# A quantised feed-forward stage whose work is dealt out anew over VectorE, ScalarE and GpSimd

### What does this kernel compute?

```python
def _act_fake_quant(x, clip_factor):
    scale = jax.nn.sigmoid(clip_factor) * jnp.max(jnp.abs(x)) / QMAX      # QMAX = 127
    return jnp.clip(_ste_round(x / scale), -QMAX - 1.0, QMAX) * scale
def _weight_fake_quant(w):
    scale = jnp.max(jnp.abs(w), axis=1, keepdims=True) / QMAX
    return jnp.clip(_ste_round(w / scale), -QMAX - 1.0, QMAX) * scale
xq = _act_fake_quant(x, clip_x[0])
gate = jnp.einsum('bsh,ih->bsi', xq, _weight_fake_quant(w_gate))          # I = 704
up = jnp.einsum('bsh,ih->bsi', xq, _weight_fake_quant(w_up))
h = _act_fake_quant(jax.nn.silu(gate) * up, clip_down[0])
return jnp.einsum('bsi,hi->bsh', h, _weight_fake_quant(w_down))
...
x = x + _L0_ffn_ref(_layernorm(x, axis=-1), ...)
```

### Which lines change?

The norm is computed by ACT as rstd * x - mean * rstd. Clipping is done after the cast, on bf16, in place of on float32 before it; weights are rounded without a clip. Turns of the weights stand between the turns of the token chunks, and DVE keeps them. In the gate loop ACT copies and scales up for every second block and Pool multiplies it by Silu; DVE does the other half. Maxima of H are taken over three blocks at once. PSUM banks and SG buffers go from three to four, rounding of y runs inside the loop, three of eight rounds of H are made by ACT, DVE adds into X, and the loops are written out.

Of the diff, the added lines are shown, less some of the waits and small operations; the lines removed stand in the kernel above.

```diff
+    SG = Zc[:].rearrange("p u t d -> p (u t d)").rearrange("p (u t) -> p u t", t=CH)
...
+    for j in range(J0):
+        for kk in range(KD):
+            jobs.append(("wint", j + 1, ru[0:rows(j), j, kk * P:(kk + 1) * P], wuq[:, kk, j * P:j * P + rows(j)]))
...
+            jobs.append(("wint", J0 + c + 1, rd[:, c, j * P:j * P + rows(j)], wdq[0:rows(j), j, c * P:(c + 1) * P]))
+    for j in range(J0):
+        for kk in range(KD):
+            jobs.append(("padded", j + 2, rg[0:rows(j), j, kk * P:(kk + 1) * P], wgq[:, kk, j * P:j * P + rows(j)]))
...
+    JC = NJ // (NCH - 2)
+    by_act = (2, 4, 6)
+    dve_rounds = lambda n: sum(i not in by_act for i in range(n))
+    NM = NCH * J0
+    on_dve = lambda m: m % J0 % 2 == 1
+    dve_items = lambda m: sum(on_dve(i) for i in range(m))
...
         def _(pool):
...
+            pool.wait_ge(s["diag"], 2)
+            for j in range(J0):
+                w = rg[0:rows(j), j, :]
+                pool.tensor_scalar(w, w, wr[0:rows(j), j:j + 1], MAGIC, ALU.mult, ALU.add).then_inc(s["padded"], 1)
+            pool.wait_ge(s["maxed"], NCH + 1)
+            pool.partition_all_reduce(sc[:, 5:6], sc[:, 4:5], P, RMAX).then_inc(s["allmax"], 1)
+            for m in range(NM):
+                if not on_dve(m):
+                    i, j = divmod(m, J0)
+                    pool.wait_ge(s["upc"], m + 1 - dve_items(m + 1))
+                    h = H[:, j, i * CH:(i + 1) * CH]
+                    pool.tensor_tensor(h, h, SG[:, m % 4, :], ALU.mult).then_inc(s["prod"], 1)
+            pool.wait_ge(s["maxed"], 3 * NCH + 2)
+            pool.partition_all_reduce(sc[:, 9:10], sc[:, 8:9], P, RMAX).then_inc(s["allmax"], 1)
...
         def _(dve):
...
+            def offsets(b):
+                sl = slice(b * TB, (b + 1) * TB)
...
+                dve.scalar_tensor_tensor(nmr[:, sl], k.mean[:, sl], -1.0, k.rstd[:, sl], ALU.mult, ALU.mult)\
+                    .then_inc(s["nmr"], 1)
...
+                if b:
+                    offsets(b - 1)
...
+            offsets(B - 1)
+            def y_max(n):
+                dve.wait_ge(s["yt"], n + 1)
+                dve.tensor_reduce(ymax[:, n:n + 1], yT[:, :, n * CH:(n + 1) * CH], AX.XY, ALU.max,
+                                  apply_absolute_value=True).then_inc(s["maxed"], 1)
...
+            for j in range(J0):
+                w = ru[0:rows(j), j, :]
+                dve.tensor_scalar(w, w, wr[0:rows(j), J0 + j:J0 + j + 1], MAGIC, ALU.mult, ALU.add).then_inc(s["wint"], 1)
+            for c in range(2):
+                w = rd[:, c, :]
+                dve.tensor_scalar(w, w, wr[:, 2 * J0 + c:2 * J0 + c + 1], MAGIC, ALU.mult, ALU.add)\
+                    .then_inc(s["wint"], 1)
...
+                for j in range((n - 2) * JC, (n - 1) * JC) if n >= 2 else []:
...
+                    dve.wait_ge(s["wturned"], j + 1)
+                    dve.tensor_scalar(dst, bank[4 + j % 3][0:m, 0:w], -MAGIC, None, ALU.add).then_inc(s["wkept"], 1)
+                y_max(n)
...
+            def round_x(n):
+                t = yT[:, :, n * CH:(n + 1) * CH]
+                dve.tensor_scalar(t, t, sc[:, 7:8], MAGIC, ALU.mult, ALU.add).then_inc(s["rounded"], 1)
+            def clip_x(n):
+                dve.wait_ge(s["cast"], n + 1)
+                t = xq[:, :, n * CH:(n + 1) * CH]
+                dve.tensor_scalar(t, t, QMAX, -QMAX - 1.0, ALU.min, ALU.max).then_inc(s["clipped"], 1)
+            def product(m):
+                i, j = divmod(m, J0)
+                dve.wait_ge(s["silu"], m + 1)
+                dve.scalar_tensor_tensor(H[:, j, i * CH:(i + 1) * CH], bank[4 + m % 4][:], cs[:, J0 + j:J0 + j + 1],
+                                         SG[:, m % 4, :], ALU.mult, ALU.mult).then_inc(s["up"], 1)
+            def h_max(g):
+                m = (g + 1) * J0 // 2
+                i, half = divmod(g, 2)
+                dve.wait_ge(s["up"], dve_items(m))
+                dve.wait_ge(s["prod"], m - dve_items(m))
+                j = half * J0 // 2
+                dve.tensor_reduce(hmax[:, g:g + 1], H[:, j:j + J0 // 2, i * CH:(i + 1) * CH], AX.XY, ALU.max,
+                                  apply_absolute_value=True).then_inc(s["maxed"], 1)
+            round_x(0)
+            round_x(1)
...
+            clip_x(0)
...
+            clip_x(1)
+            for m in range(NM):
+                i, j = divmod(m, J0)
+                if on_dve(m):
+                    product(m)
+                if j == 0 and i + 2 < NCH:
+                    round_x(i + 2)
+                if j == 2 and i:
+                    h_max(2 * i - 1)
+                if j == 4 and i + 2 < NCH:
+                    clip_x(i + 2)
+                if j == 5:
+                    h_max(2 * i)
+            h_max(2 * NCH - 1)
...
+            def round_h(n):
+                t = H[:, :, n * CH:(n + 1) * CH]
+                dve.tensor_scalar(t, t, sc[:, 11:12], MAGIC, ALU.mult, ALU.add).then_inc(s["rounded"], 1)
+            def clip_h(n):
+                dve.wait_ge(s["cast"], NCH + n + 1)
+                t = Hq[:, n % 2]
+                dve.tensor_scalar(t, t, QMAX, -QMAX - 1.0, ALU.min, ALU.max).then_inc(s["clipped"], 1)
+            def scale_out(n):
+                dve.wait_ge(s["down"], n + 1)
+                if n >= 2:
+                    dve.wait_ge(s["added"], n - 1)
+                dve.tensor_tensor(Zc[:, n % 2], k.psum[:, 4 * (n % 2):4 * (n % 2) + 4, 0:D],
+                                  sbc[:].unsqueeze(1).broadcast_to([P, TC, D]), ALU.mult).then_inc(s["y"], 1)
+            def add_out(n):
+                dve.wait_ge(s["y"], n + 1)
+                xt = k.X[:, n * TC:(n + 1) * TC, :]
+                dve.tensor_tensor(xt, xt, Zc[:, n % 2], ALU.add).then_inc(s["added"], 1)
+            round_h(0)
...
+            clip_h(0)
+            for n in range(NCH):
+                if n + 2 < NCH and n + 2 not in by_act:
+                    round_h(n + 2)
+                if n + 1 < NCH:
+                    clip_h(n + 1)
+                scale_out(n)
+                if n:
+                    add_out(n - 1)
+            add_out(NCH - 1)
...
         def _(act):
...
+            act.activation(sc[:, 12:13], sc[:, 0:1], ACT.Silu)
+            def z(n):
+                act.wait_ge(s["nmr"], n // 2 + 1)
+                if n >= 2:
+                    act.wait_ge(s["zt"], n - 1)
+                for t in range(TC):
+                    c = n * TC + t
+                    i = act.activation(Zc[:, n % 2, t, :], k.X[:, c, :], ACT.Identity, bias=nmr[:, c:c + 1],
+                                       scale=k.rstd[:, c:c + 1])
+                i.then_inc(s["z"], 1)
+            z(0)
...
+                if n + 1 < NCH:
+                    z(n + 1)
...
+            def whole_x(n):
...
+                    .then_inc(s["cast"], 1)
+            whole_x(0)
+            whole_x(1)
...
+            for m in range(NM):
+                i, j = divmod(m, J0)
+                act.wait_ge(s["gate"], m + 1)
+                if m >= 4:
+                    if on_dve(m - 4):
+                        act.wait_ge(s["up"], dve_items(m - 3))
+                    else:
+                        act.wait_ge(s["prod"], m - 3 - dve_items(m - 3))
+                act.activation(SG[:, m % 4, :], bank[m % 4][:], ACT.Silu, scale=cs[:, j:j + 1]).then_inc(s["silu"], 1)
+                if not on_dve(m):
+                    act.activation(H[:, j, i * CH:(i + 1) * CH], bank[4 + m % 4][:], ACT.Copy,
+                                   scale=cs[:, J0 + j:J0 + j + 1]).then_inc(s["upc"], 1)
+                if j == 3 and i + 2 < NCH:
+                    whole_x(i + 2)
+            def round_h(n):
+                t = H[:, :, n * CH:(n + 1) * CH]
+                act.wait_ge(s["rounded"], NCH + 1)
+                act.activation(t, t, ACT.Copy, bias=MAGIC, scale=sc[:, 11:12]).then_inc(s["sig"], 1)
+            def whole_h(n):
+                if n in by_act:
+                    act.wait_ge(s["sig"], 2 + by_act.index(n))
+                else:
+                    act.wait_ge(s["rounded"], NCH + 1 + dve_rounds(n))
+                if n >= 2:
+                    act.wait_ge(s["down"], n - 1)
+                else:
+                    act.wait_ge(s["gate"], NM)
+                act.activation(Hq[:, n % 2], H[:, :, n * CH:(n + 1) * CH], ACT.Copy, bias=-MAGIC).then_inc(s["cast"], 1)
+            for n in range(NCH):
+                whole_h(n)
+                if n + 1 in by_act:
+                    round_h(n + 1)
...
         def _(pe):
...
+                for j in range((n - 2) * JC, (n - 1) * JC) if n >= 2 else []:
+                    ready, count, src, dst = jobs[j]
+                    pe.wait_ge(s[ready], count)
+                    if j >= 3:
+                        pe.wait_ge(s["wkept"], j - 2)
...
+                    pe.transpose(bank[4 + j % 3][0:m, 0:w], src, k.ident[0:w, 0:w]).then_inc(s["wturned"], 1)
...
+            for m in range(NM):
+                i, j = divmod(m, J0)
```

(117 more changed lines are left out.)

16 lines of the change are left out of this document (1 added, 15 removed).

### Where does the old version spend its time?

One profiled execution on the slowest core, in us unless ns is written; L12 is line 12 of the kernel. 1 busy time (PEld: TensorE's weight loads), 2 busy tenths in 40 slices (PEclk: granted clock), 3 DMA queues, 4 the chain that ended last, 5 costly groups with the idle time before them and its releaser, 6 DMA issues.

```text
span 2814.4 us, 32847 instructions
## 1 busy us (share of the span) xinstructions
PE 2529.4 (90%) x11996; PEld 1879.8 (67%) x12004; DVE 1530.8 (54%) x2934; ACT 1300.8 (46%) x2168; POOL 262.2 (9%) x192
## 2 busy tenths in 40 slices
PE   3699999999656558888899999999999999999999
PEld 2355555555333345655688888888888888888887
DVE  5555645545499666664665555444444444444444
ACT  2355555555256223343566444444444444444443
POOL 4110110100100414341000000000000000000000
PEclk9699999999869778999899999999999999999999
DMA  2000000000100000000200000000000000000000
GB/s 87 0 1 1 1 1 1 1 1 1 31 0 0 17 3 1 2 2 2 68 12 9 12 16 12 12 12 12 12 12 16 12 12 12 12 12 4 8 23 31
DMA packets 48285, 33.89 MB, mean 12 GB/s; under 512 B 22736, under 2 KB 43652, under 8 KB 48004
## 3 DMA queue, kind: packets, MB, share of 16 engines
q1 hardware_dynamic: 48132, 31.87, 4.1%
HBM read 27.26 MB, written 4.19 MB: 11 GB/s over the span
## 4 chain that ended last, share of the span: by engine, by line
PE 52%; DVE 0%; DMA 0%; ACT 0%; SPq 0%; issue 0%; DVEq 0%; ACTq 0%
PE psum L2114 25%; PE psum L2127 17%; PE psum L2129 9%; PE psum L2091 0%; PE psum L1019 0%; DMA rawe<-in_L_ffn_W_dram 0%; PE psum L2099 0%; DVE X L1962 0%; DVE X L1968 0%; DVE ZE L1009 0%; DVE zT_lo L1899 0%; SPq L1843 0%; ACT zT_hi L2026 0%; ACT GT L2032 0%; ACT WS L2021 0%
## 5 line engine op out<-in xcount | busy, mean ns | idle before, releaser
L2127 PE MATMUL psum<-WS,hS_hi 128*128 128x512 f32 x2048 | 747.9, 398 | 0.0
L1938 DVE TENSOR_TENSOR hS_lo<-hF,hS_hi 128x512 fp32r<-128x512 f32 x512 | 348.1, 689 | 658.6 <-ACT hS_hi L2056 657.7
L2053 ACT ACTIVATE hF<-psum,b 128x512 f32<-128x512 f32 x512 | 352.9, 689 | 724.5 <-PE psum L2114 724.4
L2114 PE MATMUL psum<-zT_hi,WS 128*128 128x512 f32 x2048 | 644.0, 396 | 2.5 <-DVE zT_lo L1899 2.5
L2129 PE MATMUL psum<-WS,hS_lo 128*128 128x256 f32 x2048 | 572.9, 280 | 0.0
L2127 PEld LDWEIGHTS psum<-WS,hS_hi 128*128 128x128 f32 x2048 | 384.2, 188 | 99.4 <-DVE X L1968 10.1
L2129 PEld LDWEIGHTS psum<-WS,hS_lo 128*128 128x128 f32 x2048 | 386.1, 189 | 21.9
L2114 PEld LDWEIGHTS psum<-zT_hi,WS 128*128 128x128 f32 x2048 | 349.5, 188 | 70.1 <-issue 2.9
L2056 ACT ACTIVATE hS_hi<-psum,b 128x512 fp32r<-128x512 f32 x512 | 349.2, 682 | 0.0
L2114 PE MATMUL psum<-zT_lo,WS 128*128 128x512 f32 x1024 | 319.9, 393 | 0.0
L887 PE MATMUL psum<-PR,V 128*65 128x512 f32 (+1 forms) x576 | 295.9, 595 | 0.0
(11 more groups left out here) (322 smaller groups left out, 2983.8 us busy)
## 6 DMA issues: line engine op xcount, KB each, us to landing
rawe<-in_L_ffn_W_dram SPq DMA_DIRECT2D x64, 256.0 KB, 2.8
X<-in_x_dram SPq DMA_DIRECT2D x4, 1024.0 KB, 11.3
out_dram<-X SPq DMA_DIRECT2D x8, 512.0 KB, 2.9
QB<-RW SPq DMA_DIRECT2D x128, 0.5 KB, 1.7
b<-in_L_ffn_b_dram SPq DMA_DIRECT2D x1, 1024.0 KB, 6.8
H<-in_L_ffn_w_down_dram SPq DMA_DIRECT2D x1, 704.0 KB, 6.9
H<-in_L_ffn_w_gate_dram SPq DMA_DIRECT2D x1, 640.0 KB, 4.5
H<-in_L_ffn_w_up_dram SPq DMA_DIRECT2D x1, 640.0 KB, 5.8
```

What stands on the lines that cost most here:

```text
L1938: dve.tensor_tensor(hS["lo"][:, m % NH, :], hF[:, m % 2, :], f32(hS["hi"][:, m % NH, :]), ALU.subtract).then_inc(s["hs"], 1)
L2053: act.activation(hF[:, m % 2, :], bank[4 + m % 2][:], ACT.Gelu_apprx_tanh, bias=bias)
L2114: i = pe.matmul(bank[4 + m % 2][:], w1(x, e % 2, kk, f), zT[y][:, kk, c * CH:(c + 1) * CH], start=j == 0, stop=j == 5)
L2127: pe.matmul(bank[t].rearrange("p (x d) -> p x d", x=2), hS["hi"][:, m % NH, t * P:(t + 1) * P], w2_both(e % 2, f), start=f == 0, stop=False)
```

### How fast was the old version?

| | |
|---|---|
| time, median of 3 runs | 2816.24 us (2811.97 to 2821.54) |
| the profiled execution, and its span | 2816.15 us, 2814.4 us |
| busy over the span | PE 90%, DVE 54%, ACT 46%, POOL 9% |

### What was expected?

DVE was taken to bound preparation and the gate loop; gains of 8 + 12 + 12 = 32 us in preparation, gate and down, all on the path, gave 2784 us, range 2769 to 2800.

### Did it help?

The edit saved 1.1% of the run time.

The changed kernel took 2784.78 us, median of 4 runs (2775.45 to 2790.63), against 2815.03 us (median of 4, 2811.97 to 2821.54) before: a ratio of 0.9886 with a 95% interval of 0.9854 to 0.9919, so 1.1% or 30 us faster.

What follows compares the result with a forecast made beforehand.

Steps and rivals of the forecast that it cites:

- Preparation: Stage start, 756 to 815 us: norm on ACT, weights rounded in one operation, maxima between turns; ends at 806, gain 8 us.
- the pace of the last six chunks: Preparation, from 783 us: TensorE and ACT set the pace, an estimated 3.4 us per chunk, with a short tail.
- the 9.1 us of maxima: Preparation before the change: maxima of y in a row on DVE, read as 9.1 us that nothing overlaps.
- Gate and up: Second phase, 815 to 893 us: earlier Silu and shorter DVE-bound loop, less Pool's start-up; 78 us become 66, gain 12.
- a gain of 10: Start of gate and up: ACT makes two casts instead of eight, starting near 3.5 us after the scale; gain of 10.
- the loop itself: Gate loop, bound by DVE: half the products go to Pool, rounds and clips come in; 55 to 58 us instead of 63.
- Pool's start-up: Gate and up: Pool's first product pays 7.1 or 7.8 us after the cross-partition maximum; with four buffers, costs about 4 us.
- Down: Last phase, 893 to 948 us: fewer float32 passes on DVE, bf16 clip, Pool's add leaves; 43 instead of 55, gain 12.
- Outside it nothing moves: Rest of the kernel beyond the changed stage, 756 to 948 us: no change in time, so the sum is made inside.
- The strongest way to slower: Pool pays some 20 us before its first product, again at the second maximum; contended products over 2 us; 2830 us.

### Why was the prediction right?

The prediction said 2784 us, and 2784.78 was measured. The main cause of the 30 us: DVE paced this stage (busy for 90% of it; 80% in its last phase, where Pool's adds also held it up), and the change took 37.4 us of busy time off it (172.1 to 134.7 us) and moved some of the rest into its waits. The stage became 35.1 us shorter (192.2 to 157.0), and 4.6 us were lost again in the next one. Three pieces were put back singly. With the float32 clip and all rounds of H on DVE (12.0 us more busy time) the down phase grew by 6.7 us. With all products on DVE (10.8 us more) the gate phase grew by 4.9. With the maxima of y in a row, and the same busy time, the preparation grew by 4.9. These make 16.5 of the 35.1 us. The norm on ACT, the single pass over the weights and over y, the fourth buffer and the unrolled loops were not tried singly, and their part is argued from the busy times. TensorE's clock, 0.76 of full speed in the stage before and 0.81 after, explains little: identical preparations granted 0.62 to 0.71 took 47.0 to 46.4 us, and the one gate phase with full clock where the others fell to half was 2.6 us shorter.

Step by step:

- Preparation: 8 us foreseen (8.7 by its own end at 806 us, as the scale of y over all tokens was ready at 814.7), 11.7 measured. The mechanism was right (norm to ACT, one pass over the weights, maxima between the turns). The mis-sized term is the pace of the last six chunks, put at 3.4 us. ACT kept a chunk of yT at 794.65, 797.53, 800.41 and 803.28 us, so it was 2.9, ACT's own norm (2.06) and copy (1.0) with nothing between. One reading was wrong: the 9.1 us of maxima were not all bare before. TensorE turned the weights and ACT kept them beside the maxima until 810.5 us, and in a row again they cost 4.9.
- Gate and up: 12 us foreseen, 10.2 measured, but two terms were off. The first, "a gain of 10" for making two casts instead of eight before the loop: the first Silu did come 9.8 us sooner after the scale (4.4 us instead of 14.2), but holding six casts back was no gain. With all eight rounds, casts and clips put back before the loop the first Silu came 5.2 us later, and the phase was 6.6 us shorter (61.1 against 67.7). The casts and rounds were not saved but moved into the loop, where they stand between DVE's products. There Pool holds them up (a round took up to 1.79 us and a clip up to 1.21, against 0.75 and 0.43 without Pool), and ACT and TensorE wait. The second is the loop itself, 5 to 8 us less foreseen before Pool's start-up: from the first Silu to the loop's end it took 59.8 us instead of 62.6. What did shorten it is the work that left DVE: Pool's half of the products is worth 4.9 us in the changed loop. How the other 5.3 us of the phase divide between the missing float32 clips, the longer maxima, the fourth bank and the single table load in place of eight was not tried.
- Pool's start-up, said to be 7.1 to 7.8 us before its first product, was 7.32 us. Its cost, put at about 4 us, did not show: the first product began 1.1 us after its input (814.81 and 815.95 us), and in three more traces with this delay at 0.5, 0.5 and 1.4 us the phase was 67.6 us. The other direction was not in the sum: from products back to the maximum Pool stood idle for 6.05 us, and the second scale came 2.4 us later for it.
- Down: 12 us foreseen, 13.3 measured; 43 us foreseen and 42.9 measured. Both causes named are real for the phase: with the float32 clip and all rounds of H back on DVE it grew by 6.7 us, with the adds back on Pool by 4.3. But the second was no gain for the kernel: with the adds back on Pool the next stage got to its second block of statistics 3.7 us sooner, after 13.1 us instead of 16.8, so that next to nothing is left of the 4.3.
- "Outside it nothing moves" was wrong. The head of the next stage (its first statistics to its NaN maximum) took 80.2 us instead of 75.7. Pool's adds used to absorb its start-up after the second cross-partition maximum; without them Pool's first reciprocal root of the next stage pays it, 4.6 us after its input. With one 0.19 us multiplication added on Pool behind that maximum the head was 76.8 us.
- The strongest way to slower (20 us of Pool start-up, products of over 2 us) did not come. Of the 21.5 us that the kernel before shows as issue ahead of its first add, 13.8 were waiting for the first result. Pool's product of 128 x 512 took 1.26 to 1.30 us here; in the run with the extra multiplication on Pool three of the 24 took 1.67, each begun while DVE rounded y.

The sum of phases was 32 us foreseen, 35.1 measured, less the 4.6 not foreseen, 30.5. The two errors nearly cancelled, so that the total is closer than its terms is luck, the more as four executions of the changed kernel lie 15 us apart.

### What carries over to other kernels?

When one engine is busy for 90% of a stage, count what a change takes off it; here 37.4 us off went with 35.1 us of time. Don't take this for a rate: put back singly, 12.0 and 10.8 us of DVE's work cost 6.7 and 4.9 us, and a mere change of order cost 4.9. Work that is deferred into a loop is not saved: ask who in the loop waits for it, and compare with doing it all at once before. After a change that takes the last work of an engine out of a stage, look at the first thing that engine does in the next: a start-up that was hidden may now stand on the path. One small dummy operation hid it here, in one run.

### What did the runs show of the hardware?

Pool's change between the cross-partition maximum and ordinary operations costs idle time in both directions. From the maximum to an addition, multiplication or scaling it was 6.79 to 7.61 us at sixteen places in the eight traces where the input came before it was over. A memset and an affine select in between ran at once (0.10 and 0.19 us) and did not take it over; from them on it was again 7.08 to 7.61 us. It passes while Pool waits: where the input came later (11.4 us after the maximum with the casts first, 12.7 with the adds back on Pool) Pool began 0.1 us after it. The first add of the kernel before is the one exception, 7.8 us after an input that had itself come 13.8 us after the maximum. From products to the maximum it was 5.78 to 6.05 us in six traces, though the input came some 3.5 us into it, and with no Pool products before it the maximum ran at once. The Trainium skill, "GPSIMD Engine Reference", section 2.1 Instruction dispatch, says that the first call to a freshly loaded kernel pays a load of about 6 us that no instruction in the profile shows. The 5.78 to 6.05 us agree with it in size, and the 6.79 to 7.61 us of the way back are longer; that a load is what happens here no run shows.

DVE's rounds on float32 and clips on bf16, both from SBUF to SBUF with one tensor input, take turns with Pool: whichever began first ran, and the other ended nearly its own time later. In the run with the adds on Pool, Pool started at 883.66 us while DVE rounded until 885.30, and ended at 887.51, 2.2 us after; DVE's clip, begun at 885.21, ended at 888.33, 0.8 us after Pool, nearly its 0.96 alone. DVE's products with PSUM as an input (741 ns beside Pool, 754 without) and its maxima (1739 and 1755 ns) showed no such effect. The Trainium skill, "SBUF — State Buffer", section "SBUF: two separate sides", calls the port pair that the two engines share an exclusive lock and not a split of bandwidth, which either gets for a whole instruction; these rows agree.
